# The next batch's tops made ahead of the messages in an edge softmax pass

## The edit

VectorE makes the next batch's tops ahead of the current batch's messages, where it made them behind. TensorE brings the next batch's tops to its slots ahead of the current batch's sums, where it did so at the start of the next step; the first batch's are brought ahead of the loop. The result of that product moves from PSUM bank 4, which it shared with the looked-up tops and the exponentials, to bank 6, which holds the placed sums.

```diff
-        slot_tops = ps[:, 4, 256:256 + 2 * HEADS]
+        slot_tops = ps[:, 6, 384:384 + 2 * HEADS]
...
                 fold_chunks(b0)
                 for k in range(UNITS):
                     count(b1, k)
+                bring(b0)
 
                 def step(b, nxt, after, later):
-                    bring(b)
                     if nxt:
                         spread_chunks(nxt)
                     look_up(b)
...
                         count(after, 2)
                         count(after, 3)
+                    if nxt:
+                        bring(nxt)
                     sum_up(b)
                     place_sums(b)
...
                     arguments(b)
                     if after:
                         cell_hots(after, 2)
-                    messages(b)
                     if nxt:
                         batch_tops(nxt)
+                    messages(b)
                     if after:
                         mask_chunks(after)
                     merge(b, nxt)
```

## What the kernel has to compute

```python
def _L0_gnn_ref(feat, src, dst, W, attn_l, attn_r):
    ft = (feat @ W).reshape(n, H, D)              # n = 3125, H = 8, D = 32
    a1 = jnp.einsum('nhd,hd->nh', ft, attn_l)
    a2 = jnp.einsum('nhd,hd->nh', ft, attn_r)
    e = jax.nn.leaky_relu(a1[src] + a2[dst], negative_slope=ALPHA)
    m = jax.ops.segment_max(e, dst, num_segments=n)
    ex = jnp.exp(e - m[dst])
    s = jax.ops.segment_sum(ex, dst, num_segments=n)
    alpha = ex / s[dst]
    msg = ft[src] * alpha[:, :, None]
    out = jax.ops.segment_sum(msg, dst, num_segments=n)
    return jax.nn.elu(out.reshape(n, H * D))
```

## Baseline

| what | value |
|---|---|
| time, median of 3 | 2254.36 us (2252.67 to 2257.55) |
| profiled execution | 2258.05 us, span 2256.3 us |
| TensorE matmul busy | 1609.3 us (71%) |
| VectorE busy | 1363.6 us (60%) |
| ScalarE busy | 1029.1 us (46%) |
| GpSimd busy | 1130.9 us (50%) |
| gathers of edge rows, line 548 | 806, busy 830.4 us, 1030 ns each |
| messages, line 930 | 204, busy 234.8 us, 1213 ns each |

### One profiled run, no edit

The page is one execution under the profiler, slowest core; times in us unless marked ns, Lnnn a source line. Parts: engine busy times, 40 slices in busy tenths (PEclk is TensorE's granted clock), DMA queues, the critical chain, the costliest instruction groups (busy, mean ns, idle before and its releaser), DMA issues. The chain is left out here.

```text
span 2256.3 us, 35231 instructions
## 1 busy us (share of the span) xinstructions
PE 1609.3 (71%) x8901; PEld 1077.9 (48%) x8901; DVE 1363.6 (60%) x2693; ACT 1029.1 (46%) x2370; POOL 1130.9 (50%) x1178
## 2 busy tenths in 40 slices
PE   6367667667667667667654389939899973899966
PEld 4122222223222223223223278818899863788865
DVE  7899899899899889989967311153300254211115
ACT  3667667667667677676624234324000021232223
POOL 1677777777777777777723723311111027122221
PEclk9688788788788887887875589969999975899988
DMA  7456656656656556556533267651999523667643
GB/s 231 113 149 171 170 151 168 170 150 169 164 156 168 159 161 168 158 163 167 156 114 89 100 190 234 205 205 23 269 265 268 145 70 107 188 214 217 214 151 127
DMA packets 275018, 375.25 MB, mean 166 GB/s; under 512 B 64696, under 2 KB 213490, under 8 KB 274791
## 3 DMA queue, kind: packets, MB, share of 16 engines
q1 hardware_dynamic: 211648, 203.72, 32.6%
q0 software_dynamic: 50208, 141.48, 22.5%
q10 hardware_dynamic: 13078, 29.08, 3.8%
HBM read 247.01 MB, written 127.55 MB: 166 GB/s over the span
## 5 line engine op out<-in xcount | busy, mean ns | idle before, releaser
L548 POOL DMA_INDIRECT f_buf<-ftab,scol x806 | 830.4, 1030 | 278.0 <-issue 244.9
L881 DVE TENSOR_TENSOR f_cell_hot<-ps,hots 128x1800 bf16<-128x1800 f32 x155 | 313.9, 2028 | 3.4 <-issue 3.4
L645 PE MATMUL ps<-ident,f_left 128*128 128x512 f32 x204 | 189.5, 1084 | 120.0 <-ACT f_left L730 120.0
L766 ACT ACTIVATE f_rows_to<-iota,f_now_row 128x128 bf16<-128x128 f32 x816 | 249.3, 388 | 9.4 <-issue 9.3
L659 PE MATMUL ps<-f_cell_hot,f_src_hot 128*128 128x450 bf16 x816 | 179.4, 361 | 101.1 <-DVE f_cell_hot L881 79.5
L930 DVE TENSOR_TENSOR f_buf<-f_buf,ps 128x1024 f32<-128x1024 f32 x204 | 234.8, 1213 | 0.7 <-ACT ps L739 0.7
L659 PEld LDWEIGHTS ps<-f_cell_hot,f_src_hot 128*128 128x128 bf16 x816 | 79.2, 101 | 216.6 <-issue 153.1
L687 PE MATMUL ps<-f_buf,f_hot_e 128*32 128x272 f32 x1632 | 134.2, 411 | 50.6 <-DVE f_buf L930 50.6
L1756 POOL DMA_INDIRECT ys<-y_y,y_to x68 | 66.4, 976 | 202.1 <-DVE y_y L1845 191.7
L645 PEld LDWEIGHTS ps<-ident,f_left 128*128 128x128 f32 x204 | 59.9, 323 | 177.4 <-issue 172.5
L1089 PE MATMUL ps<-g_loaded,nb_parts 128*128 128x216 f16 x1500 | 139.8, 256 | 1.6 <-DMA g_loaded<-counts 1.6
(11 more groups left out here) (436 smaller groups left out, 3003.3 us busy)
## 6 DMA issues: line engine op xcount, KB each, us to landing
y_wts<-in_L_ffn_w_dram SPq DMA_DIRECT2D x68, 512.0 KB, 4.0
xs<-zero_rows SPq DMA_DIRECT2D x33, 1032.0 KB, 22.1
counts<-f_stage SPq DMA_DIRECT2D x51, 450.0 KB, 3.7
x_wts<-in_L_ffn_expert_w_dram SPq DMA_DIRECT2D x84, 256.0 KB, 3.4
xs<-zero_rows SPq DMA_DIRECT2D x51, 403.1 KB, 4.9
g_loaded<-counts ACTq DMA_DIRECT2D x10, 1350.0 KB, 14.6
f_buf<-ftab,scol POOLq DMA_INDIRECT x806
y_xr<-xs SPq DMA_DIRECT2D x34, 258.0 KB, 3.8
```

The lines of the kernel that those rows point to most:

```text
L548: nc.gpsimd.indirect_dma_start(out=buf[u][:, j, :], out_offset=None, in_=s.ftab, in_offset=bass.IndirectOffsetOnAxis(ap=s.scol[:, b * CB + ...
L645: nc.tensor.matmul(wide[:, w:w + 4, :], left[b.side][:].rearrange("p j h -> p (j h)"), bc(s.ident[:], 1, 4), start=True, stop=False)
L766: nc.scalar.activation(rows_to[:, j, :], s.iota[:], ACT.Abs, bias=now_row[b.side][:, half * n + j:half * n + j + 1])
L881: nc.vector.tensor_tensor(cell_hot[:, k * UC:(k + 1) * UC, :], bc(numbers, 1, UC), bc(now, 2, CELLS), ALU.is_equal).then_inc(last_ready if ...
```

## On the chip

The kernel now needs 1.6% less time.

The changed kernel takes 2219.97 us (median of 9 runs) against 2255.95 us (median of 10): a ratio of 0.9837, 95% interval 0.9826 to 0.9848, so 36 us faster. One of the nine executions took 3917.65 us; the comparison leaves it out. The forecast was 2253 us, with 2243 to 2263 as the range.

The account below looks back on a forecast made before the run. The prediction took GpSimd's gathers to bound the edge pass at 21.4 us a batch: 51 x 0 over the pass, perhaps 1 us won after the last gather, giving 2253 us, between 2243 and 2263.

Parts of the forecast that it names:

- That GpSimd paced the pass: Edge pass, 400 to 1000 us: GpSimd's gathers and issue fill 600.1 of 600 us, and it waits for no semaphore.
- its 21.4 us a batch: Edge pass: 28 batches take 600 us on GpSimd, 21.4 us each, which neither freed buffers nor an earlier "brought" shortens.
- 51 x 0 us: Edge pass: gain summed over its 51 batches, zero in each because GpSimd's gathers pace them.
- The terms for VectorE: Edge pass, per batch: fade wait of 0.4 us removed, merge wait of 0.6 to 0.8 us added, need still under 21.4.
- VectorE's wait for the fade: VectorE in the edge pass: 0.4 us a batch should go, since the messages, 4.61 us, then cover it.
- The new wait at the merge: Second half of VectorE's merge: waits an estimated 0.6 to 0.8 us because messages end some 2.2 us later.
- VectorE's own need: VectorE in the edge pass: rises from about 20.6 to 21.0 us a batch, still under GpSimd's 21.4.
- The rival on the faster side: Edge pass: longer gathers hide a dependence on VectorE, so 0.4 us counts in 51 batches: 2234 us; chance of faster 0.26.
- The other term of its sum: After the last gather, where no gather paces the work: perhaps 1 us won.

## Review

### Why the prediction was wrong

**That GpSimd paced the pass: right.** The prediction said that GpSimd's gathers pace the edge pass. In the kernel before, GpSimd was full from 400 to 1000 us (462.7 us busy and 137.4 us of issue), ScalarE waited 3.2 us a batch for the gathers, and VectorE's own pace was shorter than the 21.3 us that a batch took: run with the gathers unstalled, the old order needs 20.43 us a batch.

**That its 21.4 us a batch was a fixed rate: wrong, and this is the step that failed.** The prediction divided 600 us by 28 batches, took the quotient for what 16 gathers cost whatever VectorE does, and so put the gain over the pass at 51 x 0 us. The quotient is near the 21.29 us that the trace has by the starts of its batches, but it was not fixed: the change made it 20.46. The gathers' median is 946 ns, with 0.30 us between two: 16 x 1.25 = 20.0 us. The other 1.3 us a batch (34.9 + 28.7 us in some 49 batches) was gathers held behind two VectorE operations, each about 1.25 us long, that read two tensors from SBUF: the product that lays out a batch's own tops and the mask of far nodes. A gather that starts inside one ends about 0.82 us after it. The gap between the page's mean (1030 ns) and the median (946 ns) was there to be read and was not followed up.

**The main cause: the reorder shifted VectorE's two operations against the gathers, and GpSimd lost 39.7 us less.** The 806 gathers were busy for 830.4 us before and 790.7 us after, and the pass from first to last gather shrank by the same 39.7 us; the kernel gained 36 us. The cause was shown from both sides. With one input of each of the two operations moved into PSUM, the kernel before, order unchanged, took 2211.67 us, and the changed kernel took 2213.46 us: without the stalls the change is worth nothing. The gathers were then busy for 768.5 and 771.6 us. And with an unneeded VectorE addition of 0.42 us in each step, the kernel before became faster, 2226.82 against 2254.02 us, its stalls (the gathers' busy time above 806 x 0.945 us) down from 68.7 to 40.9 us. Moving the tops ahead of the messages on VectorE alone took 2217.76 us, so TensorE's part of the change and the other PSUM bank were not needed for it. TensorE's granted clock, 0.82 before and 0.87 to 0.88 after, is not what set the pace: in the kernel before with the two inputs moved a batch took 20.43 us at a clock of 0.84 and 20.46 us at 0.91.

**The terms for VectorE: the waits right, the sum too high, and of no weight.** VectorE's wait for the fade (the factor that rescales the running state), forecast to go at 0.4 us a batch, went. The new wait at the merge, for the placed sums, forecast at 0.6 to 0.8 us, was 17.3 / 29 = 0.6 us. VectorE's own need, forecast to go from 20.6 to 21.0 us, was 20.43 us in the old order and 20.48 us in the new by the two runs with both inputs moved. The order is no gain for VectorE; it only left the gathers less stalled, until VectorE's pace was the limit: 20.46 us a batch.

**The rival on the faster side named the right place.** The prediction allowed that the longer gathers might hide a dependence on VectorE, at 2234 us. The dependence was there; it was priced by the wait for the fade, 0.4 us a batch, and not by the stalls themselves, 1.3 us, of which all above the 0.5 us between 20.0 and VectorE's 20.46 could be won: 0.83 us in some 49 batches, 41 us. The range, 2243 to 2263, held no such case. The other term of its sum, about 1 us won after the last gather, is too small to be told from the spread of the runs: in the two profiled executions the stretch behind the last gather took 1111.1 and 1109.5 us.

**What stays open.** Why the old order settled on a phase with large stalls, and the new one on a phase with small ones, was not worked out, nor whether TensorE's higher clock had a share in it. The traces show that the copy of a batch's left terms, the first work on gathered rows, followed the last gather of its batch by 1.9 to 2.0 us before, and by 3.4 to 4.6 us after. They also show that the 21.29 us are a mean: before the change batches of 20.3 to 20.5 us alternated with batches of 21.9 to 22.6 us, and VectorE waited for TensorE's product ahead of the tops in every second one (14 waits in 28 batches, up to 1.7 us). Whether the changed kernel would slow by added VectorE work is open too: with the same addition it took 2215.25 us, but in that profile TensorE's clock was 0.95 to 0.99 instead of 0.87 to 0.88 and the wait for the placed sums fell from 17.3 to 9.9 us, which makes up for most of the added work; that the clock was the reason was not tested.

### What to carry to other kernels

An engine that never waits is not for that reason at its fastest: compare the mean of its repeated instruction with the median, look at what another engine was doing where the long ones start, and take the median for its floor if an experiment without the stalls bears it out (here 20.06 us a batch against the 20.0 of the median). Where VectorE works beside gathers issued by GpSimd, count its long operations with two SBUF inputs, and put one of the inputs in PSUM where there is room: here eight columns of a constant made the old kernel 1.9% faster. A reorder that gains in such a pass may only have changed a phase, so test it against a kernel in which the contention is gone before explaining it by its dependences.

### What the runs showed of the hardware that was not expected

- A `tensor_tensor` (1.23 us) or `scalar_tensor_tensor` (1.28 us) of VectorE with two SBUF inputs holds an indirect transfer of GpSimd that starts while it runs: 0.945 us became up to 1.98 us, ending 0.81 to 0.83 us after the operation in every case of the two kernels compared in which over about 0.13 us of it were left. Of 499 gathers that started inside long VectorE operations with at most one SBUF input, in the kernel before, none took over 0.96 us. With one of the inputs in PSUM, at the same length (1.22 and 1.27 us), a gather at 601.84 us, inside an `own_tops` that ran from 601.67 to 602.89 us, took 0.95 us.
- Shorter operations with two SBUF inputs hold a gather too, by less: with the two long ones changed, a gather at 451.37 us, inside the rescaling of the state (0.43 us from 451.27 us), took 1.14 us.
- VectorE is hardly held in turn: the 15 `own_tops` of the changed kernel that started up to 0.05 us behind a gather's start took 1.224 to 1.242 us, where 1.225 us is usual.
- The hold shows as busy time of the gather, not as a wait: GpSimd's list of waits from 400 to 1000 us shows 137.4 us of issue, none longer than 0.3 us, and nothing else in the kernel before, where the stalls were largest.
- In the kernel before, 0.42 us of work added to VectorE in each batch made the kernel 27 us faster, the gathers' busy time 27.8 us smaller.
- With the gathers stalled, the two engines fell into step: in the changed kernel GpSimd took 20.47 us a batch and VectorE 20.46, with hardly a wait between them; without the stalls GpSimd took 20.11 and ran ahead of VectorE's 20.48.
